# The adapter product of a fused feed-forward layer: one full-float32 matmul a tile becomes two matmuls on high and low parts

## The chip, the cores and the metric

The kernel runs on one core of one Trainium2 chip. The metric is the device time of one execution in microseconds (us), the median of three runs.

## The reference

The program is one transformer-like block for 128 requests of 32 tokens with 512 features. The change lies in its second half, the feed-forward part with a low-rank adapter for each request:

```python
# second half of reference(): x is (128, 32, 512), itok_B_0_23 picks one of 32 adapters a request
base_out = jnp.einsum('bti,oi->bto', x, W) + b
A  = lora_As[adapter_mapping]            # (B, 512, 16)
Bm = lora_Bs[adapter_mapping]            # (B, 16, 512)
lora_h   = jnp.einsum('bti,bir->btr', x, A)
lora_out = jnp.einsum('btr,bro->bto', lora_h, Bm)
y = base_out + lora_out * 2.0
...
w = (w_int - z_int[g_idx]).astype(scales.dtype) * scales[g_idx]     # 4-bit weights, 512 x 512
out = x + jnp.einsum('bsi,io->bso', y, w) + bias
```

The first half is a conditional mixing step and an attention layer; it is the same in both kernels.

## The kernel before

The first half ends at about 980 us. `ffn_weights` then folds the dequantised 4-bit matrix into W and into all 32 adapters' B, so that what is left for a tile of 128 tokens (4 requests) is x·C + (h masked)·(rows of B of its 4 requests) + a bias row. C is kept as a high part and a low part in the reduced format that TensorE takes in fast (float32r in the code, fp32r in the trace); the rows of B are stored as plain float32 in a scratch tensor in memory, `lora_bf`, by four transfers of SyncE (`b_out`, line 1115).

`feed_forward` then goes through 32 tiles, in rings of four buffers (q = 0..3) and in pairs (m = 0, 1). In the text "first" of a pair is p = 0 and "second" p = 1. Each engine has its own written-out order; the first ring (`body(0, True)`) and the last stand apart from the loop.

- TensorE, for a pair: `adapt` makes h for both tiles (16 matmuls, line 1334). Then `layer` for each tile: 12 matmuls x·C (lines 1347 to 1349), in their middle `turn`, the four transposes of the tile two further on (line 1322), and last the adapter product (line 1352), which takes `h_t` and `b_rows` in full float32 and adds the bias through a row of ones.
- ScalarE: `step` copies the transposed tile out of PSUM (line 1376) and makes its high part (line 1378). `exchange` loads the x tile four further on (line 1390), stores the finished tile (line 1385) and gathers one of the four requests' rows of B (line 1395). It stands behind the pair's second `step`.
- VectorE: `keep_own` masks h (line 1440), `split` makes the low part of x (line 1429), `finish` adds the residual (line 1448).
- GpSimd: `select` copies the four requests' A out of a table (line 1301).
- SyncE: gathers the other rows of B (line 1279), all four requests for the first ring and three from then on, each as one transfer of 16 rows.

ScalarE and SyncE enter `feed_forward` with a wait for the four stores of `lora_bf` (`b_stored`). The x tile that `turn` needs for tile n was loaded by the `exchange` of tile n - 4, and `turn` of tile n stands in the `layer` of tile n - 2.

Of the kernel before, what the change touches and what calls it, by code (L numbers as in the profile page):

```python
# [23 lines left out]
P = 128  # L24
# [14 lines left out]
R = 16  # L39
# [1004 lines left out]
def ffn_weights(nc, t, f, scratch):  # L1044
# [3 lines left out]
    with ExitStack() as ctx:  # L1048
# [19 lines left out]
        b_out = sb("b_out", [P, 4, D])  # L1068
# [22 lines left out]
        bias_done = sem("bias_done")  # L1091
        b_stored = f["b_stored"]
# [4 lines left out]
        @block.sync  # L1097
        def _(sp):
            wv = t["L0_cond2_W"].rearrange("(kk jh j) i -> jh kk j i", jh=2, j=4)
            for jh in range(2):  # L1100
                sp.dma_start(w_raw[jh * HP:(jh + 1) * HP, :, :], wv[jh]).then_inc(w_in, 16)
            sp.dma_start(lora_b[:, :, :], t["L0_cond2_lora_Bs"].rearrange("(m s) r o -> (s r) m o", m=4))\
                .then_inc(lora_in, 16)

            sp.dma_start(f["slots"][:, :], t["itok_B_0_23"].rearrange("(a b) -> a b", a=1)).then_inc(f["const_in"], 16)
            for half in range(2):
                sp.dma_start(f["mask"][64 * half:64 * half + 64, :], t["adapter_mask"]).then_inc(f["const_in"], 16)
            sp.dma_start(f["adapters"][:, :, :], t["L0_cond2_lora_As"].rearrange("s (p k) r -> p s (k r)", k=KB))\
                .then_inc(f["const_in"], 16)
            sp.wait_ge(f["x_stored"], 16 * NC)  # L1110
            for q in range(RING):
                sp.dma_start(f["x1"][q][:, :], x1_rows[q * P:(q + 1) * P, :]).then_inc(f["x1_in"][q], 16)
            for m in range(4):
                sp.wait_ge(mul_copied, 5 + m + 1)
                sp.dma_start(scratch["lora_bf"][m * P:(m + 1) * P, :], b_out[:, m, :]).then_inc(b_stored, 16)

        @block.vector
        def _(dve):
# [44 lines left out]
            for q in range(4):  # L1163
                ins = nc.vector.tensor_copy(f["b_rows"][q][64:65, :], b_row[64:65, :])
            ins.then_inc(bias_done, 1)
            for m in range(4):
                dve.wait_ge(mul_done, 6 + m)
                nc.vector.tensor_copy(b_out[:, m, :], b_ps[m][:, :]).then_inc(mul_copied, 1)

        @block.scalar  # L1170
        def _(act):
# [11 lines left out]
            for k in range(4):  # L1183
                act.wait_ge(mul_done, k + 1)
                nc.scalar.activation(f["c_hi"][:, k, :], mul_ps[k % 2][:, :], ACT.Copy).then_inc(c_hi_done, 1)

        @block.gpsimd
        def _(pool):

            for q in range(4):  # L1190
                nc.gpsimd.memset(f["b_rows"][q][64:128, :], 0.0).then_inc(f["rows_zero"], 1)
            for q in range(2):
                nc.gpsimd.memset(f["h_t"][q][64:128, :], 0.0).then_inc(f["rows_zero"], 1)
            pool.wait_ge(f["rows_zero"], 6)
            for q in range(2):
                nc.gpsimd.memset(f["h_t"][q][64:65, :], 1.0).then_inc(f["rows_zero"], 1)
            pool.wait_ge(f["rows_zero"], 8)
            pool.wait_ge(w_hi_done, 1)
            nc.gpsimd.tensor_tensor(w_lo[:, :, :], w_raw[:, :, :], w_hi[:, :, :].bitcast(F32), ALU.subtract)\
                .then_inc(w_lo_done, 1)  # L1200
# [39 lines left out]
def feed_forward(nc, t, f, scratch, out):  # L1240

    TURN_AT = 2
    with ExitStack() as ctx:
# [18 lines left out]
        h_masked = sem("h_masked")  # L1262
        f_done = sem("f_done")
# [8 lines left out]
        def _(sp):  # L1272
            sp.wait_ge(const_in, 64)

            def gather(n, q, batches):

                for b in range(batches):
                    s = sp.value_load(slots[0:1, bass.ds(n * BT + b, 1)], min_val=0, max_val=NSLOT - 1)
                    sp.dma_start(f["b_rows"][q][b * R:(b + 1) * R, :], scratch["lora_bf"][bass.ds(s * R, R), :])\
                        .then_inc(b_rows_in[q], 16)  # L1280
# [31 lines left out]
        def _(pe):  # L1312
# [25 lines left out]
            def layer(i, q, first, turn_next):  # L1338
# [11 lines left out]
                pe.wait_ge(h_masked, n + 1)  # L1350
                pe.wait_ge(b_rows_in[q], 64 * (i + 1))
                pe.matmul(f_ps[p][:, :], f["h_t"][p][:, :], f["b_rows"][q][:, :], start=False, stop=True).then_inc(f_done, 1)  # L1352
# [17 lines left out]
        def _(act):  # L1370
# [8 lines left out]

            def exchange(n, q, load_next=True):  # L1380
# [11 lines left out]
            def gather(n, q):  # L1392
                b = BT - 1
                s = act.value_load(slots[0:1, bass.ds(n * BT + b, 1)], min_val=0, max_val=NSLOT - 1)
                act.dma_start(f["b_rows"][q][b * R:(b + 1) * R, :], scratch["lora_bf"][bass.ds(s * R, R), :])\
                    .then_inc(b_rows_in[q], 16)
# [4 lines left out]
            def body(i, first, last=False):  # L1401

                for m in range(2):
                    step(i, 2 * m, first)
                    step(i, 2 * m + 1, first)
                    if m == 0 and not first:
                        for q in (2, 3):
                            exchange(RING * (i - 1) + q, q)
# [14 lines left out]
        def _(dve):  # L1423
# [8 lines left out]
            def keep_own(i, m, first):  # L1432
# [3 lines left out]
                for p in range(2):  # L1436
                    if not (first and m == 0):
                        dve.wait_ge(f_done, 2 * pair + p - 1)
                    rows = slice(64 * p, 64 * p + 64)
                    nc.vector.tensor_tensor(f["h_t"][p][0:64, :], h_ps[m][rows, :], mask[rows, :], ALU.mult)\  # L1440
                        .then_inc(h_masked, 1)

# [26 lines left out]
def build(nc, t, out):  # L1469
# [3 lines left out]
        "kc": dram("s_kc", [NTOK, KVR]), "x1": dram("s_x1", [NTOK, D]), "lora_bf": dram("s_lora_bf", [NSLOT * R, D]),  # L1473
    }
    with ExitStack() as outer:
# [10 lines left out]
        with ExitStack() as ctx:  # L1486
# [18 lines left out]
            "b_rows": [sb(f"b_rows{i}", [P, D]) for i in range(RING)],  # L1505
            "h_t": [sb(f"h_t{i}", [P, P]) for i in range(2)],
# [36 lines left out]
```

## Time and profile before

| | us |
|---|---|
| median of 3 runs (lowest to highest) | 1174.69 (1172.8 to 1177.21) |
| the profiled execution, its own time | 1177.66 |
| its span in the trace | 1175.5 |
| granted clock of TensorE, mean over the span | 0.975 of full |

The profiled execution is 3.0 us above the median. Its span is 2.2 us shorter than its time. All stretches below are microseconds from the start of that span. In the trace one full-float32 matmul of the adapter product is two records on TensorE.

### The profile page before, as it was taken

What the parts mean: (1) busy time and instruction counts of PE and PEld (TensorE: products, weight loads), DVE (VectorE), ACT (ScalarE), POOL (GpSimd) and SP (SyncE); (2) the same over time, 40 slices, a digit from 0 to 9 for tenths busy, and PEclk for the clock granted to TensorE, in tenths of its full rate; (3) what the DMA queues carried; (4) which work ended last, traced back from release to release, by engine and by line L of the source; (5) the groups of instructions that cost most, each with busy time, mean ns of one, the idle gap of its engine ahead of it and who ended that gap; (6) DMA issues with size and microseconds to landing.
All of it is one profiled execution on the core that took longest, in us unless ns stands there. A gap on an engine that the chain in (4) does not pass through costs nothing. (4 is left out here: it accounts for less than half of the span.)

```text
span 1175.5 us, 24712 instructions
## 1 busy us (share of the span) xinstructions
PE 1117.3 (95%) x8128; PEld 911.2 (78%) x8128; DVE 676.7 (58%) x1029; ACT 434.9 (37%) x866; POOL 264.2 (22%) x400
## 2 busy tenths in 40 slices
PE   5999986899999999999999999999999985799998
PEld 5888875787888888887888888887888863577776
DVE  2455545565766667666676676765766547333332
ACT  4777763332333324333333323333333313122221
POOL 3111102222222222322232222322232202122210
PEclk9999998899999999999999999999999996899999
DMA  7676721323213232232322322323223216144443
GB/s 206 201 212 215 219 79 50 81 64 93 81 49 98 62 91 80 58 99 54 91 80 65 99 57 81 88 66 100 71 57 97 57 49 164 50 141 135 138 146 108
DMA packets 89624, 118.40 MB, mean 101 GB/s; under 512 B 26731, under 2 KB 42738, under 8 KB 89462
## 3 DMA queue, kind: packets, MB, share of 16 engines
q1 hardware_dynamic: 80054, 101.33, 30.6%
q10 hardware_dynamic: 9536, 16.65, 4.6%
q8 instruction: 17, 0.28, 0.1%
q14 instruction: 17, 0.14, 0.0%
HBM read 60.25 MB, written 24.12 MB: 72 GB/s over the span
## 5 line engine op out<-in xcount | busy, mean ns | idle before, releaser
L921 POOL TENSOR_TENSOR rot<-rot_a,rot_b 128x512 f32<-128x512 f32 x128 | 192.8, 1517 | 599.2 <-DVE rot_b L951 599.2
L814 PE MATMUL o_ps<-n_hi,c_hi 128*128 128x512 f32 x512 | 210.0, 410 | 2.5 <-DVE c_lo L991 2.5
L816 PE MATMUL o_ps<-n_hi,c_lo 128*128 128x512 f32 x512 | 203.8, 398 | 0.0
L815 PE MATMUL o_ps<-n_lo,c_hi 128*128 128x512 f32 x512 | 203.6, 398 | 0.0
L991 DVE TENSOR_TENSOR c_lo<-bank,c_hi 128x1024 fp32r<-128x1024 f32 x64 | 78.4, 1225 | 157.0 <-ACT c_hi L886 157.0
L762 PE MATMUL bank<-q_split,w_hi 128*128 128x256 f32 x512 | 145.7, 285 | 2.9 <-PEq L70 2.9
L763 PE MATMUL bank<-q_split,w_lo 128*128 128x256 f32 x512 | 145.6, 284 | 0.0
L764 PE MATMUL bank<-q_split,w_hi 128*128 128x256 f32 x512 | 145.5, 284 | 0.0
L766 PE MATMUL bank<-q_split,w 128*128 128x256 f32 x512 | 145.4, 284 | 0.0
L765 PE MATMUL bank<-q_split,w 128*128 128x256 f32 x512 | 145.4, 284 | 0.0
L814 PEld LDWEIGHTS o_ps<-n_hi,c_hi 128*128 128x128 f32 x512 | 97.3, 190 | 46.5 <-issue 27.6
L890 ACT ACTIVATE soft<-soft 128x1024 f32<-128x1024 f32 x32 | 34.0, 1061 | 248.8 <-DVE soft L967 248.8
L871 ACT ACTIVATE heads<-bank 64x512 f32<-64x512 f32 x128 | 75.7, 591 | 134.6 <-PE bank L766 134.5
L886 ACT ACTIVATE c_hi<-bank 128x1024 fp32r<-128x1024 f32 x64 | 65.6, 1025 | 141.2 <-PE bank L799 77.2
L816 PEld LDWEIGHTS o_ps<-n_hi,c_lo 128*128 128x128 f32 x512 | 97.3, 190 | 23.1
L815 PEld LDWEIGHTS o_ps<-n_lo,c_hi 128*128 128x128 f32 x512 | 97.2, 190 | 19.2
L762 PEld LDWEIGHTS bank<-q_split,w_hi 128*128 128x128 f32 x512 | 98.7, 193 | 6.0 <-issue 4.6
L763 PEld LDWEIGHTS bank<-q_split,w_lo 128*128 128x128 f32 x512 | 98.8, 193 | 1.4
L764 PEld LDWEIGHTS bank<-q_split,w_hi 128*128 128x128 f32 x512 | 98.9, 193 | 0.0
L765 PEld LDWEIGHTS bank<-q_split,w 128*128 128x128 f32 x512 | 98.8, 193 | 0.0
L766 PEld LDWEIGHTS bank<-q_split,w 128*128 128x128 f32 x512 | 98.7, 193 | 0.0
L951 DVE TENSOR_TENSOR rot_a<-bank,tab 128x512 f32<-128x512 f32 x128 | 85.9, 671 | 21.3 <-PE bank L766 21.0
(156 smaller groups left out, 1882.4 us busy)
## 6 DMA issues: line engine op xcount, KB each, us to landing
heads<-rot SPq DMA_DIRECT2D x512, 64.0 KB, 2.0
x_in<-in_x SPq DMA_DIRECT2D x16, 512.0 KB, 6.0
wo<-in_L_attn_w_o SPq DMA_DIRECT2D x8, 1024.0 KB, 5.5
x_res<-in_x SPq DMA_DIRECT2D x16, 512.0 KB, 4.1
s_x<-x_out SPq DMA_DIRECT2D x16, 512.0 KB, 3.2
out<-y ACTq DMA_DIRECT2D x32, 256.0 KB, 3.2
x<-s_x ACTq DMA_DIRECT2D x28, 256.0 KB, 3.1
b_rows<-s_lora_bf SPq DMA_DIRECT2D x100, 32.0 KB, 2.1
```

What stands on the lines that cost most here:

```text
L762: pe.matmul(out, w["w0_hi"][:, cols], q_split[:, 0, :], start=True, stop=False)
L763: pe.matmul(out, w["w0_lo"][:, cols], q_split[:, 0, :], start=False, stop=False)
L764: pe.matmul(out, w["w0_hi"][:, cols], q_split[:, 1, :], start=False, stop=False)
L765: pe.matmul(out, w["w1"][:, cols], q_split[:, 2, :], start=False, stop=False)
L766: mm = pe.matmul(out, w["w1"][:, cols], q_split[:, 3, :], start=False, stop=True)
L814: pe.matmul(o_ps[:, tl, :], c_hi[:, j, toks], w["n_hi"][:, n, :], start=(n == 0), stop=False)
L815: pe.matmul(o_ps[:, tl, :], c_hi[:, j, toks], w["n_lo"][:, n, :], start=False, stop=False)
L816: mm = pe.matmul(o_ps[:, tl, :], c_lo[:, j, toks], w["n_hi"][:, n, :], start=False, stop=(n == 15))
L871: nc.scalar.activation(heads[0:64, 0:4:2, g, :], source[0:64, :, :], ACT.Copy)
L921: nc.gpsimd.tensor_tensor(rot[:, :, g, :], rot_a[g % 2][:, :, :], rot_b[g % 2][:, :, :], ALU.add).then_inc(rope_added, 1)
L951: ins = nc.vector.tensor_tensor(dst[:, :, :].rearrange("p x (b s) -> p x b s", s=S), src.unsqueeze(1).to_broadcast(both), tab[:, m, :, :]. ...
L991: nc.vector.tensor_tensor(view(c_lo), weighed[:, :, tl, :, :], view(c_hi).bitcast(F32), ALU.subtract).then_inc(c_lo_done, 1)
```

## The change

The scratch tensor holds each row of B twice, as a high and a low part (2 x 512), and so does `b_out`: ScalarE makes the high part out of PSUM, VectorE the low one. A gather brings both parts with one transfer of 16 rows of 4 KB. `b_rows[q]` has two planes: plane 1 has the low rows, the bias's high and low part in rows 64 and 96, and zeros. Plane 0 has the high rows in partitions 0 to 63, and a copy of them in 64 to 127 that ScalarE makes in a new step, `double`. VectorE makes of h: `h_own` (float32), its high part in `h_split[0:64]` and in `h_ones[0:64]`, and its low part in `h_split[64:128]`. The product is two matmuls in the reduced format: h_split with plane 0, h_ones with plane 1.

```diff
 # ffn_weights
-                sp.dma_start(scratch["lora_bf"][m * P:(m + 1) * P, :], b_out[:, m, :]).then_inc(b_stored, 16)
+                sp.dma_start(scratch["lora_bf"][m * P:(m + 1) * P, :, :], b_out[:, m, :, :].bitcast(F32)).then_inc(b_stored, 16)
...
             for q in range(4):
-                ins = nc.vector.tensor_copy(f["b_rows"][q][64:65, :], b_row[64:65, :])
+                ins = nc.vector.tensor_copy(f["b_rows"][q][64:65, 1, :], b_row[64:65, :])
+            ins.then_inc(bias_done, 1)
+            dve.wait_ge(bias_done, 1)
+            for q in range(4):
+                ins = nc.vector.tensor_tensor(f["b_rows"][q][96:97, 1, :], b_row[64:65, :],
+                                              f["b_rows"][q][64:65, 1, :].bitcast(F32), ALU.subtract)
             ins.then_inc(bias_done, 1)
             for m in range(4):
-                dve.wait_ge(mul_done, 6 + m)
-                nc.vector.tensor_copy(b_out[:, m, :], b_ps[m][:, :]).then_inc(mul_copied, 1)
+                dve.wait_ge(b_hi_done, m + 1)
+                nc.vector.tensor_tensor(b_out[:, m, 1, :], b_ps[m][:, :], b_out[:, m, 0, :].bitcast(F32), ALU.subtract)\
+                    .then_inc(mul_copied, 1)
...
+            for m in range(4):
+                act.wait_ge(mul_done, 6 + m)
+                nc.scalar.activation(b_out[:, m, 0, :], b_ps[m][:, :], ACT.Copy).then_inc(b_hi_done, 1)
 # feed_forward, SyncE (ScalarE's gather alike)
-                    sp.dma_start(f["b_rows"][q][b * R:(b + 1) * R, :], scratch["lora_bf"][bass.ds(s * R, R), :])\
-                        .then_inc(b_rows_in[q], 16)
+                    rows = scratch["lora_bf"][bass.ds(s * R, R), :, :]
+                    sp.dma_start(f["b_rows"][q][b * R:(b + 1) * R, :, :].bitcast(F32), rows).then_inc(b_rows_in[q], 16)
 # TensorE
-                pe.wait_ge(h_masked, n + 1)
+                pe.wait_ge(h_split_done, n + 1)
+                pe.wait_ge(h_ones_done, n + 1)
                 pe.wait_ge(b_rows_in[q], 64 * (i + 1))
-                pe.matmul(f_ps[p][:, :], f["h_t"][p][:, :], f["b_rows"][q][:, :], start=False, stop=True).then_inc(f_done, 1)
+                pe.wait_ge(b_doubled, n + 1)
+                pe.matmul(f_ps[p][:, :], f["h_split"][p][:, :], f["b_rows"][q][:, 0, :], start=False, stop=False)
+                pe.matmul(f_ps[p][:, :], f["h_ones"][p][:, :], f["b_rows"][q][:, 1, :], start=False, stop=True)\
+                    .then_inc(f_done, 1)
 # ScalarE
+            def double(i, q):
+
+                act.wait_ge(b_rows_in[q], 64 * (i + 1))
+                nc.scalar.activation(f["b_rows"][q][64:128, 0, :], f["b_rows"][q][0:64, 0, :], ACT.Copy).then_inc(b_doubled, 1)
...
                     step(i, 2 * m, first)
                     step(i, 2 * m + 1, first)
+                    double(i, 2 * m)
+                    double(i, 2 * m + 1)
                     if m == 0 and not first:
 # VectorE
-                    nc.vector.tensor_tensor(f["h_t"][p][0:64, :], h_ps[m][rows, :], mask[rows, :], ALU.mult)\
+                    split, ones = f["h_split"][p], f["h_ones"][p]
+                    nc.vector.tensor_tensor(f["h_own"][p][:, :], h_ps[m][rows, :], mask[rows, :], ALU.mult)\
                         .then_inc(h_masked, 1)
+                    nc.vector.tensor_tensor(split[0:64, :], h_ps[m][rows, :], mask[rows, :], ALU.mult).then_inc(h_hi_done, 1)
+                    nc.vector.tensor_tensor(ones[0:64, :], h_ps[m][rows, :], mask[rows, :], ALU.mult).then_inc(h_ones_done, 1)
+                    dve.wait_ge(h_masked, 2 * pair + p + 1)
+                    dve.wait_ge(h_hi_done, 2 * pair + p + 1)
+                    nc.vector.tensor_tensor(split[64:128, :], f["h_own"][p][:, :], split[0:64, :].bitcast(F32), ALU.subtract)\
+                        .then_inc(h_split_done, 1)
```

Where the change puts its instructions is read from each engine's program (a line, the operation, what it writes and reads, its shape, and in brackets the semaphores that it waits for). First ScalarE in the first ring, second pair, before:

```order
L1376 ACTIVATE xt<-xt_ps 128x512 [waits x1_turned]
L1378 ACTIVATE xt_hi<-xt 128x512 [waits xt_copied]
L1376 ACTIVATE xt<-xt_ps 128x512 [waits x1_turned]
L1378 ACTIVATE xt_hi<-xt 128x512 [waits xt_copied]
L1390 DMA x_0<-s_x 128x512 [waits y_done]
L1385 DMA out<-y 128x512
```

The same place in the changed kernel:

```order
L1395 ACTIVATE xt<-xt_ps 128x512 [waits x1_turned]
L1397 ACTIVATE xt_hi<-xt 128x512 [waits xt_copied]
L1395 ACTIVATE xt<-xt_ps 128x512 [waits x1_turned]
L1397 ACTIVATE xt_hi<-xt 128x512 [waits xt_copied]
L1402 ACTIVATE b_rows<-b_rows 64x512 [waits b_rows_in2]
L1402 ACTIVATE b_rows<-b_rows 64x512 [waits b_rows_in3]
L1414 DMA x_0<-s_x 128x512 [waits y_done]
L1409 DMA out<-y 128x512
```

The load of x (line 1390, now 1414) came to stand behind two copies that wait for the gathered rows of the ring's third and fourth tile (`b_rows_in2`, `b_rows_in3`).

Second, ScalarE inside the loop, the second half of its body, in the changed kernel (ISA and REGISTER_ALU are work of the engine's sequencer):

```order
L1395 ACTIVATE xt<-xt_ps 128x512 [waits f_done,x1_turned]
L1397 ACTIVATE xt_hi<-xt 128x512 [waits xt_copied]
L1402 ACTIVATE b_rows<-b_rows 64x512 [waits b_rows_in2]
L1402 ACTIVATE b_rows<-b_rows 64x512 [waits b_rows_in3]
L1414 ISA [waits y_done]
L1414 DMA x_0<-s_x 128x512
```

Before, the rows of line 1402 were not there, and the load (line 1390) followed the high part of x (line 1378) at once. The loop's first half is alike, with `b_rows_in0` and `b_rows_in1` and one ISA more ahead of the copies.

Third, VectorE at the head of a pair in the loop, before:

```order
L1438 ISA [waits h_done]
L1440 TENSOR_TENSOR h_t<-h_ps,mask 64x128 [waits f_done] x2
L1426 ISA
L1428 REGISTER_ALU [waits xt_hi_done]
L1429 TENSOR_TENSOR xt_lo<-xt,xt_hi 128x512 [waits f_done]
```

And in the changed kernel, for the first tile of the pair (the second tile's are the same):

```order
L1464 ISA [waits h_done]
L1468 TENSOR_TENSOR h_own<-h_ps,mask 64x128 [waits h_split_done,f_done]
L1470 TENSOR_TENSOR h_split<-h_ps,mask 64x128
L1471 TENSOR_TENSOR h_ones<-h_ps,mask 64x128
L1472 REGISTER_ALU
L1474 TENSOR_TENSOR h_split<-h_own,h_split 64x128 [waits h_hi_done,h_masked]
```

One masking product of a tile became three and a subtraction, ahead of the pair's work on x (line 1429).

## Rows read from the trace of the kernel before

**Rows 1.** Busy by stretch: PE, PEld, DVE, ACT, POOL, granted clock, DMA share, GB/s.

```profile
1015.00:1019.00 4.00, 0.00 (x0) 0.00 (x0) 1.39 (x2) 1.52 (x3) 1.69 (x6) 0.50 0.09 27
1019.00:1025.00 6.00, 5.83 (x27) 4.84 (x28) 0.58 (x2) 0.11 (x1) 1.91 (x9) 0.50 0.13 34
1040.00:1150.00 110.00, 110.00 (x610) 81.23 (x609) 39.41 (x71) 28.31 (x47) 22.42 (x93) 1.00 0.49 144
```

**Rows 2.** Chain that ended last, one pair of the loop: start, length, what.

```profile
1085.41 0.47 PE xt_ps L1322 x4
...
1087.04 0.23 PE f_ps L1349
1087.27 0.86 PE f_ps L1352 x2
1088.13 1.02 PE h_ps L1334 x16
...
1090.74 0.47 PE xt_ps L1322 x4
```

**Rows 3.** Groups by line and shape, 1030 to 1160: busy us, mean ns | idle before.

```profile
L1378 ACT ACTIVATE xt_hi<-xt 128x512 fp32r<-128x512 f32 x28 | 17.7, 632 | 0.9
L1440 DVE TENSOR_TENSOR h_t<-h_ps,mask 64x128 f32<-64x128 f32 x28 | 8.1, 288 | 6.4 <-PE h_ps L1334 6.0
```

**Rows 4.** Timeline of one pair: start, length, engine, line, work [idle before].

```profile
1084.15 0.69 DVE L1448 TENSOR_TENSOR y<-f_ps,x 128x512 f32<-128x512 f32 x1 [0.16 <-PE f_ps L1352]
1085.92 0.60 ACT L1376 ACTIVATE xt<-xt_ps 128x512 f32<-128x512 f32 x1 [2.74 <-PE xt_ps L1322]
1086.55 0.63 ACT L1378 ACTIVATE xt_hi<-xt 128x512 fp32r<-128x512 f32 x1
1086.69 0.34 ACTq L1390 DMA_DIRECT2D x<-s_x  x1
1090.35 0.68 PEld L1322 LDWEIGHTS xt_ps<-ident_f,x 128*128 128x128 f32 x4
```

**Rows 5.** Line 1390 on ScalarE's sequencer, 1086 to 1088; then landing times, 1040 to 1150.

```profile
L1390 ACTq FUSED_REGOPS  x1: 52/52/52, 1086.6 to 1086.6; - x1
...
DMA to landing us min/median/max: 2.6/3.0/3.6
```

**Rows 6.** VectorE, 1079.8 to 1080.3: lines 1440 and 1426, first and last start.

```profile
L1440 DVE TENSOR_TENSOR h_t<-h_ps,mask x2: 283/288/293, 1079.9 to 1080.2; 64x128 f32<-64x128 f32 x2
L1426 DVEq FUSED_REGOPS  x1: 46/46/46, 1079.9 to 1079.9; - x1
```

**Rows 7.** SyncE's waits, 1040 to 1150: total us, times, longest.

```profile
SPq L1278 <- PE f_ps L1352: 15.1, 19, 1.3
```

**Rows 8.** Timeline of the start of the feed-forward part.

```profile
1006.74 5.65 SPq L1115 DMA_DIRECT2D s_lora_bf<-b_out  x4
1011.34 0.69 DVE L1168 COPY b_out<-sc_ps 128x512 f32<-128x512 f32 x1 [1.12 <-PE sc_ps L1236]
1014.14 0.60 ACT L1376 ACTIVATE xt<-xt_ps 128x512 f32<-128x512 f32 x1 [13.23 <-DMA s_lora_bf<-b_out]
1015.16 19.03 SPq L1279 DMA_DIRECT2D b_rows<-s_lora_bf  x17
1019.17 1.97 PE L1334 MATMUL h_ps<-xt,lora_a 128*64 128x128 f32 x16 [4.97 <-POOL lora_a L1301]
```

**Rows 9.** The page, part 6: a store of 512 KB in 128 partitions, us to landing.

```profile
s_x<-x_out SPq DMA_DIRECT2D x16, 512.0 KB, 3.2
```

**Rows 10.** Line 1279 on SyncE, 1015.0 to 1029.6: first and last start, and landing.

```profile
L1279 SPq DMA_DIRECT2D b_rows<-s_lora_bf x14: 315/315/357, 1015.2 to 1029.3; - x14
...
DMA to landing us min/median/max: 1.7/1.7/2.5
```

**Rows 11.** Chain: the first x tile that an exchange loads is turned.

```profile
1034.06 0.47 PE xt_ps L1322 x4
```

**Rows 12.** TensorE by stretch around an earlier pause (as Rows 1, TensorE alone).

```profile
167.50:170.50 3.00, 0.06 (x2) 1.00 0.45 131
172.00:175.20 3.20, 3.20 (x17) 0.50 0.02 5
```

More of the change, by code:

```diff
@@ L1067, in ffn_weights @@
         bt_lo = sb("bt_lo", [P, 4, 4, P], F32R)
-        b_out = sb("b_out", [P, 4, D])
+        b_out = sb("b_out", [P, 4, 2, D], F32R)
         z_ps = [ps(f"z_ps{i}", [P, D]) for i in range(2)]
@@ L1091, in ffn_weights @@
         bias_done = sem("bias_done")
+        b_hi_done = sem("b_hi_done")
         b_stored = f["b_stored"]
@@ L1190, in _ @@
             for q in range(4):
-                nc.gpsimd.memset(f["b_rows"][q][64:128, :], 0.0).then_inc(f["rows_zero"], 1)
+                nc.gpsimd.memset(f["b_rows"][q][64:128, 1, :].bitcast(F32), 0.0).then_inc(f["rows_zero"], 1)
             for q in range(2):
-                nc.gpsimd.memset(f["h_t"][q][64:128, :], 0.0).then_inc(f["rows_zero"], 1)
+                nc.gpsimd.memset(f["h_ones"][q][64:128, :].bitcast(F32), 0.0).then_inc(f["rows_zero"], 1)
             pool.wait_ge(f["rows_zero"], 6)
             for q in range(2):
-                nc.gpsimd.memset(f["h_t"][q][64:65, :], 1.0).then_inc(f["rows_zero"], 1)
-            pool.wait_ge(f["rows_zero"], 8)
+                for one in (64, 96):
+                    nc.gpsimd.memset(f["h_ones"][q][one:one + 1, :].bitcast(F32), 1.0).then_inc(f["rows_zero"], 1)
+            pool.wait_ge(f["rows_zero"], 10)
             pool.wait_ge(w_hi_done, 1)
@@ L1262, in feed_forward @@
         h_masked = sem("h_masked")
+        h_hi_done = sem("h_hi_done")
+        h_ones_done = sem("h_ones_done")
+        b_doubled = sem("b_doubled")
+        h_split_done = sem("h_split_done")
         f_done = sem("f_done")
@@ L1394, in gather @@
                 s = act.value_load(slots[0:1, bass.ds(n * BT + b, 1)], min_val=0, max_val=NSLOT - 1)
-                act.dma_start(f["b_rows"][q][b * R:(b + 1) * R, :], scratch["lora_bf"][bass.ds(s * R, R), :])\
-                    .then_inc(b_rows_in[q], 16)
+                rows = scratch["lora_bf"][bass.ds(s * R, R), :, :]
+                act.dma_start(f["b_rows"][q][b * R:(b + 1) * R, :, :].bitcast(F32), rows).then_inc(b_rows_in[q], 16)
             act.wait_ge(const_in, 64)
@@ L1438, in keep_own @@
                         dve.wait_ge(f_done, 2 * pair + p - 1)
+                        dve.wait_ge(h_split_done, 2 * pair + p - 1)
                     rows = slice(64 * p, 64 * p + 64)
-                    nc.vector.tensor_tensor(f["h_t"][p][0:64, :], h_ps[m][rows, :], mask[rows, :], ALU.mult)\
+                    split, ones = f["h_split"][p], f["h_ones"][p]
+                    nc.vector.tensor_tensor(f["h_own"][p][:, :], h_ps[m][rows, :], mask[rows, :], ALU.mult)\
                         .then_inc(h_masked, 1)
+                    nc.vector.tensor_tensor(split[0:64, :], h_ps[m][rows, :], mask[rows, :], ALU.mult).then_inc(h_hi_done, 1)
[4 more added lines that the diff above has]
+                        .then_inc(h_split_done, 1)
             def finish(i, q, first):
@@ L1472, in build @@
         "q_t0": dram("s_q_t0", [P, NTOK]), "q_t1": dram("s_q_t1", [QR1, NTOK]), "k_t": dram("s_k_t", [P, NTOK]),
-        "kc": dram("s_kc", [NTOK, KVR]), "x1": dram("s_x1", [NTOK, D]), "lora_bf": dram("s_lora_bf", [NSLOT * R, D]),
+        "kc": dram("s_kc", [NTOK, KVR]), "x1": dram("s_x1", [NTOK, D]),
+        "lora_bf": nc.dram_tensor("s_lora_bf", [NSLOT * R, 2, D], F32).ap(),
     }
@@ L1504, in build @@
             "c_hi": sb("fc_hi", [P, KB, D], F32R), "c_lo": sb("fc_lo", [P, KB, D], F32R),
-            "b_rows": [sb(f"b_rows{i}", [P, D]) for i in range(RING)],
-            "h_t": [sb(f"h_t{i}", [P, P]) for i in range(2)],
+            "b_rows": [sb(f"b_rows{i}", [P, 2, D], F32R) for i in range(RING)],
+            "h_own": [sb(f"h_own{i}", [64, P]) for i in range(2)],
+            "h_split": [sb(f"h_split{i}", [P, P], F32R) for i in range(2)],
+            "h_ones": [sb(f"h_ones{i}", [P, P], F32R) for i in range(2)],
             "slots": sb("slots", [1, B], I32), "mask": sb("mask", [P, P]),
```

## The prediction

> **What bounds the kernel now.** The change lies in the feed-forward part, so I first read busy time by stretch. In the loop TensorE is busy for 110.0 of 110 us at the full granted clock, while VectorE has 39.4, ScalarE 28.3 and GpSimd 22.4 [rows 1]. The chain that ended last says the same: in the loop it is TensorE from matmul to matmul, without a wait. A pair costs, in the chain, 16 matmuls for h (1.02 us), and for each tile 12 fast matmuls of 0.23 us, the transposes (0.47 us) and the adapter product (0.86 us) [rows 2]. From one pair's second turn (1085.41) to the next pair's first (1090.74) it takes 5.33 us [rows 2]. So whatever is taken off TensorE in the loop is gained, until another wait takes its place. Ahead of the loop it is different: from 1015 to 1019 TensorE does nothing, and until 1025 its clock is at half [rows 1].
>
> **What is removed.** The product of two records, 0.86 us a tile, becomes two fast matmuls of the size of line 1349, each 0.23 us: 0.46 us [rows 2]. That is 0.40 us a tile, 0.8 us a pair. For 30 tiles (2 to 31) it is 11.9 us; tiles 0 and 1 are counted in the start, below.
>
> **What VectorE gets.** For each tile three operations more of 64x128, 0.29 us each [rows 3]. For the first tile of a pair the parts are ready about 4 x 0.32 = 1.3 us after h, for the second about 2.6 us. TensorE needs the first after 12 matmuls and a turn (some 3.3 us), the second some 3.7 us later. VectorE's work for a pair rises from 3.3 us (2 x 0.29 and 4 x 0.69 [rows 3, 4]) to 5.1, where TensorE's is at least 1.02 + 2 x (12 x 0.23 + 0.47 + 0.46) = 8.4. The operations lie beside matmuls and I cost them at nothing. Without that cover it would be 1.3 us a pair.
>
> **What ScalarE gets, in the loop.** Two copies a pair. No row has 64x512 from SBUF to SBUF; the nearest is 0.63 us for the high part of x [rows 3], and I take that. ScalarE has the time, but the copies stand ahead of the x load (line 1390), and that load has little room. In the timeline it is issued at 1086.69, and the transposes that need it load their first weights at 1090.35 [rows 4], 3.66 us later. It takes 2.6 to 3.6 us to land, median 3.0 [rows 5]. Room: 0.7 us at the median. The change shortens TensorE's way between the two by 0.40 us, since one adapter product lies there. The question is what the copies add. The load is an order of the sequencer. On VectorE the sequencer was already at line 1426 at 1079.9 while the second product of line 1440, which stands ahead of it, started only at 1080.2 [rows 6]. So a sequencer goes past an operation whose waits are met and that only queues. If ScalarE does too, the copies cost only their passing on. No row prices that; it lies between nothing and 0.3 us (the gap in rows 6), and I take 0.15. Gathers of twice the bytes may slow the load's landing by another 0.15 us (bounds nothing and 0.3, by the spread of its landings). Then the room is 0.66 - 0.40 - 0.15 - 0.15, about nothing, and with the spread of landings I put a stall of 0.1 us (0 to 0.2) at the first turn of each of 13 pairs: **1.3 us** lost. SyncE's gathers still fit: it waited 15.1 us in 110 [rows 7], in which some 24 tiles go (a tile is now half of 1.02 + 2 x 4.09), so 0.6 us a tile, more than the 0.40 us by which a tile gets shorter.
>
> **What the start gets.** Here I see the price that decides. In the first ring SyncE issues all 16 gathers one by one. ScalarE now stands in front of the load of tile 4's x until the copies for tiles 2 and 3 have passed, and the last of those waits for the 16th gather. Would it let the load pass? At 1084.84 the finished tile that the load waits for was there [rows 4]; yet its first sequencer work is at 1086.6 [rows 5], when the high part of x, ahead of it, had got its own wait and started at 1086.55 [rows 4]. So an operation whose semaphore is missing holds the sequencer. The working:
> - The last store of b_out is issued at 1012.06 (1006.74 + 5.65 - 0.33) [rows 8]. ScalarE's high part (0.60 us from PSUM [rows 4], and some 0.06 for the handover) goes ahead of VectorE's 0.69: 1012.72. The four low parts of the bias, 4 x 0.69 us on VectorE, delay the first stores, but are made up before the last. A store of 512 KB lands after 3.2 us [rows 9]: 1015.9, where ScalarE was let go at 1014.14 [rows 8], +1.8 (from +0.7, if only the copy counts, to +2.9, if the four stores queue).
> - The first gather is issued 1.0 us later (as 1015.16 after 1014.14), the next ones every 1.085 us (14.1 us for 13 steps [rows 10]): the 16th at 1016.9 + 16.3 = 1033.2. It lands after 1.7 us (up to 2.5) [rows 10]: 1034.9.
> - The load of x follows 0.25 us later, lands after 3.0: 1038.2. The chain shows the turn 0.39 us behind its first weight load (1090.74 against 1090.35 [rows 2, 4]): 1038.6. Before it was at 1034.06 [rows 11]. So **4.5 us** are lost (3.3 to 6.0).
> - TensorE would have been there at about 1034, so it pauses for some 4.7 us. After the 4.97 us pause it ran 5.83 us of work at clock 0.50 [rows 1, 8], which cost half of it, 2.9 us; after a pause of 2.9 us it ran 3.2 us at 0.50 [rows 12], which cost 1.6. I take **2.4 us** (0 to 2.9).
>
> A rule of the Trainium skill speaks against the hold. Its page "Perfetto Trace Analysis", section "DVE / Act Engine Instruction", has such an instruction wait for its semaphores in a queue of its own, while the sequencer is ready to fetch the next one. By that rule the copies would hold nothing at the start and the 4.5 and 2.4 us would fall away; 1086.6 against 1084.84 does not look like it, so the sum goes by the rows, and the rule is a rival.
>
> **The sum.** -11.9 + 4.5 + 2.4 + 1.3 = -3.5 us. The profiled execution took 1177.66 us (span 1175.5 and 2.2 around it), and would take 1174.2. It lies 3.0 us over the median of the runs, so against the median I forecast 1174.69 - 3.5 = **1171 us**. With all bounds the low way (-11.9 + 3.3) it is 1166, the high way (-11.9 + 6.0 + 2.9 + 2.6) 1174.3.
>
> **Rivals.**
> 1. *The start does not hold.* ScalarE's sequencer passes copies that still wait, so x of tile 4 comes as before. All 32 tiles give 12.7 us, the later b_out costs 0.7, the loop 1.3: -10.7, 1164 us. For it speaks the second product of VectorE that was passed [rows 6]; but its wait was met. Against it speaks 1086.6. The skill's rule above is this rival. Chance 0.15.
> 2. *The copies hold the load in every pair (slower).* If the sequencer gets no further than the operation that runs, the load waits until the second copy has started, 2 x 0.63 = 1.26 us later in place of 0.15. The stall is then 1.26 + 0.40 + 0.15 - 0.66 = 1.15 us, for 13 pairs 15 us in place of 1.3: -3.5 + 13.7 = +10.2, 1185 us. It decides from a stall of 0.38 us a pair on, where the sum is nothing. For it: only VectorE was seen to go past a queued operation, and by one. Chance 0.15.
> 3. *The gathers come too late in the loop,* or VectorE's parts do, so that the product waits. SyncE's 0.6 us of wait a tile and VectorE's 5.1 of 8.4 us speak against it; if it ate the loop's whole gain, the start's 4.5 and 2.4 us would be left: 1182 us. Chance 0.04.
>
> **How the numbers follow.** The forecast case has 0.66. A difference of 0.5%, 5.9 us, is about what a measurement of this kernel can tell from no change: faster is below 1168.8, slower above 1180.6. The forecast case alone runs from 1166 to 1175, about a quarter of it below 1168.8. Faster: 0.15 + 0.17 = 0.32. Slower: rival 2, and 0.03 for what I have not priced: 0.18. The rest, 0.50, is no change. The range reaches down to take in rival 1, and up past the forecast case to where slower begins; rivals 2 and 3 stay out: 1162 to 1180.
>
> **What would show it.** In the changed kernel the chain should show two matmuls of 0.23 us in place of the 0.86. ScalarE should issue the load of tile 4's x near 1035, behind the 16th gather; TensorE should idle ahead of that turn for 4 to 5 us and run at clock 0.50 for some microseconds after it. In the loop the load should be issued about 0.3 us after the high part of x starts, and TensorE should wait for x by 0 to 0.2 us a pair. I am wrong if the load is issued ahead of the 16th gather's landing (rival 1), if it waits for the copies to run (rival 2), or if TensorE waits for parts of h or for the copies themselves.

## The result and the profile after

| | before | changed |
|---|---|---|
| median of 20 runs each (lowest to highest), us | 1174.9 (1172.6 to 1178.3) | 1173.14 (1168.11 to 1175.42) |
| ratio to before, 95% interval | | 0.9972 [0.9962, 0.9981] |
| span of the profiled execution, us | 1175.5 | 1171.3 |

By the ratio, which goes over all the runs, the changed kernel is 0.28% faster, about 3.3 us, which is within the 0.5% of no change; the sum had said 3.5. (The medians alone lie 1.8 us apart; the runs of the kernel before scatter over 5.7 us, those of the changed one over 7.3.) The two profiled executions differ by 4.2 us, but in the changed one the attention layer, which is the same code, ended 1.8 us sooner. So parts are compared from events inside the second half: from the start of the first `adapt` to the end of the span it was 156.3 us before (1175.49 - 1019.17 [rows 8]), and is now 152.6 (1171.29 - 1018.66). This measure leaves one cost of the change out: the first `adapt` starts 9.07 us after the last matmul of `ffn_weights` (1018.66 - 1009.59), where it was 7.87 (1019.17 - 1011.30). The line of the first `adapt`:

```profile
1018.66 1.97 PE L1349 MATMUL h_ps<-xt,lora_a 128*64 128x128 f32 x16 [5.55 <-POOL lora_a L1316]
```

First the loop. Busy by stretch of the changed kernel (columns as [rows 1]):

```profile
1032.20:1038.50 6.30, 0.00 (x0) 0.00 (x0) 0.46 (x2) 0.63 (x1) 1.63 (x7) 0.90 0.51 144
1038.50:1044.00 5.50, 5.42 (x15) 4.46 (x16) 1.38 (x2) 1.23 (x2) 0.00 (x0) 0.50 0.44 140
1045.00:1155.00 110.00, 109.78 (x665) 87.91 (x664) 59.01 (x154) 45.70 (x76) 25.48 (x96) 1.00 0.61 180
```

In the last row TensorE is still the bound: 109.78 of 110 us at the full clock. VectorE has risen from 39.4 to 59.0 us and ScalarE from 28.3 to 45.7, both far from full. The chain of one pair (as [rows 2]) shows the two short matmuls in place of the 0.86, and 4.94 us from second turn to the next pair's first (1093.53 - 1088.59), where it was 5.33. That is 0.39 us less for one adapter product. From the start of the fifth pair's `adapt` to the end it takes 106.4 us (1171.29 - 1064.87), where it was 115.8 (1175.49 - 1059.72): 9.35 us less for 24 tiles. The chain:

```profile
1088.59 0.47 PE xt_ps L1337 x4
...
1090.46 0.23 PE f_ps L1369
...
1090.91 1.02 PE h_ps L1349 x16
...
1093.53 0.47 PE xt_ps L1337 x4
```

ScalarE in that pair (timeline, as [rows 4]) issues the x load 0.15 us after the high part of x has started, and 0.50 us before the first of the two copies ahead of it starts. The first weights of that tile are read 3.25 us later (1093.13), where it was 3.66:

```profile
1089.73 0.63 ACT L1397 ACTIVATE xt_hi<-xt 128x512 fp32r<-128x512 f32 x1
1089.88 0.34 ACTq L1414 DMA_DIRECT2D x<-s_x  x1
1090.38 0.63 ACT L1402 ACTIVATE b_rows<-b_rows 64x512 fp32r<-64x512 f32 x1
...
1093.13 0.68 PEld L1337 LDWEIGHTS xt_ps<-ident_f,x 128*128 128x128 f32 x4
```

For that load over the stretch 1045 to 1155 the trace gives who waited (total us, times) and the landing (as [rows 5]). In some 13 pairs the weight loads of the turn (PEld) wait 1.2 us for it, and landing rose from 3.0 to 3.3 us at the median:

```profile
  PEld xt_ps L1337: 1.2, 4
...
DMA to landing us min/median/max: 2.9/3.3/4.5
```

The new work, by line (as [rows 3]; 1045 to 1155), is as long as it was taken to be:

```profile
L1402 ACT ACTIVATE b_rows<-b_rows 64x512 fp32r<-64x512 f32 x26 | 15.0, 621 | 0.3
L1474 DVE TENSOR_TENSOR h_split<-h_own,h_split 64x128 fp32r<-64x128 f32 x26 | 7.5, 288 | 0.8
```

So the loop gives what was expected of it. The start takes most of it back: the first two rows by stretch show TensorE with nothing to do from 1032.2 to 1038.5, then at half clock. The chain there (start, length, what) runs from SyncE's 16th gather over ScalarE's copy and the x load to the turn of tile 4:

```profile
1032.23 2.04 DMA b_rows<-s_lora_bf
1034.28 0.02 issue
1034.30 0.01 ACT b_rows L1402
1034.31 4.23 DMA x<-s_x
1038.54 0.04 issue
1038.58 1.13 PE xt_ps L1337 x4
```

ScalarE's timeline shows the same from its side. The high part of x, behind which the load stood before, starts at 1028.39; the last copy waits 4.11 us for the gathered rows, and 0.01 us after it starts the load is issued:

```profile
1014.18 0.60 ACT L1395 ACTIVATE xt<-xt_ps 128x512 f32<-128x512 f32 x1 [3.96 <-DMA s_lora_bf<-b_out]
...
1028.39 0.63 ACT L1397 ACTIVATE xt_hi<-xt 128x512 fp32r<-128x512 f32 x1
1029.57 0.63 ACT L1402 ACTIVATE b_rows<-b_rows 64x512 fp32r<-64x512 f32 x1 [0.55 <-DMA b_rows<-s_lora_bf]
1034.30 0.63 ACT L1402 ACTIVATE b_rows<-b_rows 64x512 fp32r<-64x512 f32 x1 [4.11 <-DMA b_rows<-s_lora_bf]
1034.31 0.40 ACTq L1414 DMA_DIRECT2D x<-s_x  x1
```

### The profile page after: what moved, and what is told of

The parts are those of the page before. It is cut to its first block and busy times, and to the rows that moved or that the text cites. A ratio compares the mean times of both kernels' runs of the same rounds, so it can differ in the third digit from the quotient of the medians.

```text
span 1171.3 us, 24977 instructions
## 1 busy us (share of the span) xinstructions
PE 1105.7 (94%) x8128; PEld 910.5 (78%) x8128; DVE 700.0 (60%) x1129; ACT 456.0 (39%) x902; POOL 267.0 (23%) x402
```

## The experiments

Theory 1 is the prediction's: each tile saves 0.40 us, the copies cost nothing by themselves, and what is missing is one hold at the start, where an x load stands behind copies that wait for rows, with the clock's fall after it. The rivals are that the copies or VectorE's parts cost in every pair, or that the start's gap has another cause. The last column is from the first `adapt` to the end of the span, in the profiled run; it leaves the first half's scatter out, and it is empty where spare matmuls ahead of the first `adapt` put its start off.

| kernel | median us | ratio to before, interval | adapt to end |
|---|---|---|---|
| exchange ahead of copies, first ring | 1171.34 | 0.9964 [0.9951, 0.9977] | 151.4 |
| no copies | 1166.13 | 0.9922 [0.9903, 0.9942] | 142.7 |
| pause filled with matmuls | 1169.94 | 0.995 [0.9935, 0.9965] | 148.6 |
| before, with the hold | 1180.3 | 1.0044 [1.0029, 1.006] | 161.0 |
| exchange ahead of copies, everywhere | 1168.02 | 0.9935 [0.9919, 0.995] | 147.5 |
| ... and first pause filled | 1169.57 | 0.9953 [0.9935, 0.9971] | |
| high rows gathered twice | 1197.3 | 1.0184 [1.0165, 1.0202] | 177.2 |
| VectorE with more work | 1173.3 | 0.9975 [0.9963, 0.9986] | 153.1 |
| first ring's gathers shared | 1164.73 | 0.9909 [0.9894, 0.9925] | 145.5 |
| shared, exchange ahead everywhere | 1166.0 | 0.9921 [0.9907, 0.9934] | 143.9 |
| shared, ahead, first pause filled | 1163.7 | 0.9901 [0.9886, 0.9916] | |
| before, shared, first pause filled | 1172.08 | 0.9977 [0.9965, 0.9989] | 153.6 |

**The load ahead of the copies in the first ring.** Only there, the copies move behind the exchange:

```diff
-                    double(i, 2 * m)
-                    double(i, 2 * m + 1)
+                    if not (first and m == 1):
+                        double(i, 2 * m)
+                        double(i, 2 * m + 1)
...
                             exchange(RING * i + q, q, not last)
+                    if first and m == 1:
+                        double(i, 2)
+                        double(i, 3)
```

> The changed kernel, only that in the first ring's second pair ScalarE's exchange (x loads of tiles 4 and 5, stores, gathers) stands ahead of the two copies that wait for the gathered rows; in the loop nothing is changed. Theory 1 (the loop gives about 0.74 us a pair, and the start takes back most of it: x of tile 4 comes 6.3 us late, and TensorE then runs at half clock for 5 to 6 us): the pause of 6.4 us ahead of the turn of tile 4 is gone, and with it 6.3 us and some 2.5 us of clock: 1173.1 - 8.8 = 1164.3 us (1163 to 1166). Theory 2 (the start's pause is made up later anyway, and the small gain is what the loop gives after its new waits): 1172 to 1174 us.

It took 1171.3 us, so theory 1's 1164 missed. The gap ahead of tile 4 was gone, and a gap of 4.5 us stood ahead of the turn of tile 6. The chain of this kernel tells why:

```profile
1039.23 2.02 DMA b_rows<-s_lora_bf
1041.28 0.05 ACT b_rows L1402
1041.37 0.06 ACTq L1414
1041.52 3.57 DMA x<-s_x
1045.13 1.13 PE xt_ps L1337 x4
```

The same hold one step on: SyncE comes to the second ring's gathers only after the first's 16, and the copies of tiles 4 and 5 hold the load of tile 6. The expectation had looked at one queue position and not at the next one.

**No copies.** The copies and their waits go, and rows 64 to 127 of plane 0 stay zero, so the low part of h times the high rows is left out.

```diff
-                    double(i, 2 * m)
-                    double(i, 2 * m + 1)
...
-                pe.wait_ge(b_doubled, n + 1)
```

> The changed kernel without ScalarE's copies of the high rows: rows 64 to 127 of plane 0 are set to zero once, so the product of the high rows with the low part of h is left out; TensorE's matmuls are the same. Theory 1 (the copies cost only by the hold at the start, and nothing in the loop): the same as the kernel with the load ahead of the copies in the first ring, 1163 to 1166 us, and within 2 us of that run. Theory 2 (the copies also cost in the loop, on ScalarE, at the x load): lower than that run by more than 3 us, 1161 or less.

1166.1 us. ScalarE issues tile 4's load at 1028.41, as soon as the high part of x has started, 5.9 us sooner than the changed kernel, and TensorE has no gap from there on:

```profile
1028.41 0.63 ACT L1396 ACTIVATE xt_hi<-xt 128x512 fp32r<-128x512 f32 x1
1028.41 0.40 ACTq L1413 DMA_DIRECT2D x<-s_x  x1
```

From the first adapt it takes 13.6 us less than before, and 9.9 less than the changed kernel, in which the gap (6.4) and the half clock after it (half of 5.42 us, 2.7) make 9.1. The medians differ by less, 7 us: this kernel's profiled execution took 1163.27 us, 2.9 below its median, and its six runs go from 1162.5 to 1169.4. In the loop the copies cost little: from the fifth pair's `adapt` to the end it takes 106.0 us without them (1161.50 - 1055.47) and 106.4 with them. The expectation had also put this kernel within 2 us of the one above. It is 5.2 us faster, since the one above still had a hold.

**The pause filled.** 22 spare 128x512 matmuls ahead of the turn of tile 4:

```diff
                     if k == TURN_AT and turn_next:
+                        if first and q == 2:
+                            for _ in range(22):
+                                pe.matmul(pad_ps[:, :], xt_hi[q][:, 0, :], f["c_hi"][:, 0, :], start=True, stop=True)
                         turn(*turn_next)
```

> The changed kernel with 22 more matmuls of 128x512 (about 5.1 us at the full clock) into a PSUM tile that nothing reads, ahead of the turn of tile 4, where TensorE would pause for 6.4 us. The hold of the x load stays. Theory 1 (the pause costs twice: by its length and by the half clock after it, on 5.4 us of work): the clock stays full, the matmuls hide in the pause, 2.7 us are won: 1170.4 us (1169 to 1172). Theory 2 (the half clock costs nothing, as the next x loads would have held TensorE anyway): 1173 us (1172.5 to 1174.5).

1169.9 us, as expected. The clock stays up (busy by stretch):

```profile
1038.00:1044.00 6.00, 6.00 (x32) 4.81 (x32) 1.88 (x3) 2.97 (x5) 0.00 (x0) 1.00 0.56 166
```

From the first adapt it gains 4.0 us, of which 1.1 is not the clock's: x landed after 3.09 us here and after 4.23 in the changed kernel.

**The hold put into the kernel before.** ScalarE waits for the fourth tile's rows ahead of the first ring's exchange, with no copy:

```diff
+                    if first and m == 1:
+                        act.wait_ge(b_rows_in[3], 64)
                     if m == 1:
```

> The kernel before, only that in the first ring's second pair ScalarE waits for the gathered rows of tile 3 ahead of its exchange: the hold alone, with none of the change. In the trace of before the rows of tile 3 were there at 1035.8, the load would be issued at 1036.0 in place of 1029.9 and land 3 to 4.2 us later, so the turn of tile 4 would be at 1039.5 to 1040.5 in place of 1033.9. Theory 1: 5.5 to 6.5 us, and 2.5 for the half clock: 1174.9 + 8.5 = 1183.4 us (1181 to 1185). Theory 2 (such a pause at the start is made up later): 1175 to 1177 us.

It took 1180.3 us, 5.2 over before by the ratio: slower, as expected, and just under the range of 1181 to 1185. The mechanism is there by itself, without any of the change's work, but smaller: the load is issued at 1030.64 and the gap is 3.06 us (1030.59 to 1033.65), since in the kernel before the gathers begin earlier (3.9 us after the last matmul of `ffn_weights`, 1012.01 - 1008.16, against 5.6 in the changed kernel, 1015.19 - 1009.59) and the x load landed in 2.97 us. The clock falls after this shorter gap too, to 0.50 for part of this stretch:

```profile
1034.00:1039.00 5.00, 5.00 (x16) 3.35 (x15) 1.39 (x2) 1.23 (x2) 0.71 (x3) 0.66 0.53 146
```

**The exchange ahead of the copies in every pair.**

```diff
-                    double(i, 2 * m)
-                    double(i, 2 * m + 1)
                     if m == 0 and not first:
...
                             exchange(RING * i + q, q, not last)
+                    double(i, 2 * m)
+                    double(i, 2 * m + 1)
```

> The changed kernel with its 32 copies kept, but in every pair the exchange (x load, store of out, gather) stands ahead of the two copies on ScalarE's queue, and not in the first ring alone. Theory 1 (all that the copies cost is that a copy waiting for its rows stands ahead of x loads, in the first ring for tile 4 and, once that is mended, in the second ring for tile 6): no gap of more than 1 us on TensorE after the first product, no half clock after about 1023, and the time of the kernel without copies, 1166 us (1165 to 1168). Rival A (the copies also cost by themselves: ScalarE's time, SBUF traffic, or because they now stand behind some 2.4 us of transfer issues and the products wait for them): 1170 us or more, with products that wait for the copies in every pair. Rival B (the hold moves again, to a third ring): a gap of 4 us one ring later and 1171 us.

1168.0 us, at the edge of what theory 1 gave. No load stands behind a copy, and still three gaps are left between 1038 and 1046 (0.56, 1.33 and 0.17 us), one of them above the 1 us that was expected at most. ScalarE's timeline shows that now the steps of tiles 4 and 5 stand behind the copies:

```profile
1033.04 0.63 ACT L1402 ACTIVATE b_rows<-b_rows 64x512 fp32r<-64x512 f32 x1 [3.88 <-issue]
1036.59 0.63 ACT L1402 ACTIVATE b_rows<-b_rows 64x512 fp32r<-64x512 f32 x1 [2.92 <-DMA b_rows<-s_lora_bf]
1037.25 0.60 ACT L1395 ACTIVATE xt<-xt_ps 128x512 f32<-128x512 f32 x1
```

In every order something stands behind a copy, so it is the lateness of the 16th gather that has to go.

**And the first pause filled.** 22 spare matmuls behind the first two turns.

```diff
             turn(0, 0, True)
             turn(0, 1, True)
+            for _ in range(22):
+                pe.matmul(pad_ps[:, :], f["c_hi"][:, 0, 0:P], f["c_hi"][:, 0, :], start=True, stop=True)
             body(0, True)
```

> The same order as in the kernel with the exchange always ahead, and 22 spare 128x512 matmuls behind the first two turns, in the pause ahead of the first adapt, so that TensorE is busy there (their result is not used). If the half clock after that pause costs what its windows say (in the kernel without copies the clock is half from 1018.85 to about 1023.3, 4.5 us of work at half speed), the gain on the kernel with the exchange always ahead is 2.2 us: 1164 us (1163 to 1165.5) if that one takes 1166. Rival: the pause's end is set by something the spare matmuls delay, or the clock falls all the same: no gain, or a loss of up to 1 us.

No gain (1169.6 us; the intervals of the two overlap): the rival. The stretch from 1018.5 ran at full clock, as meant. But the rows came no earlier, so the gaps grew to 3.7 us (1.02, 0.60 and 2.11), and behind the last the clock fell again. The spare matmuls also ended too late: the first `adapt` started 10.06 us after the last matmul of `ffn_weights` (1019.42 - 1009.36), and 9.11 without them (1018.82 - 1009.71), which takes about 1 us of the gain away. By stretch:

```profile
1018.50:1024.00 5.50, 5.50 (x38) 4.38 (x37) 1.96 (x8) 0.63 (x1) 1.89 (x8) 1.00 0.22 51
...
1043.60:1047.00 3.40, 3.35 (x10) 2.81 (x11) 0.00 (x0) 2.22 (x4) 0.99 (x5) 0.55 0.77 242
```

**The high rows gathered twice.** The on-chip copy is undone and a second transfer fills the other 64 partitions (on ScalarE's queue alike):

```diff
                     sp.dma_start(f["b_rows"][q][b * R:(b + 1) * R, :, :].bitcast(F32), rows).then_inc(b_rows_in[q], 16)
+                    sp.dma_start(f["b_rows"][q][64 + b * R:64 + (b + 1) * R, 0, :].bitcast(F32), rows[:, 0, :]).then_inc(b_rows_in[q], 16)
...
-                    double(i, 2 * m)
-                    double(i, 2 * m + 1)
```

> The on-chip copy undone: the high rows are gathered a second time, by a second DMA into the other 64 partitions, so ScalarE makes no copy and waits for none; the two packed matmuls and VectorE's parts stay. Theory 1: ScalarE's queue holds nothing, but SyncE issues 3 more gathers a tile. SyncE waits only 16.8 us of 110 in the changed kernel, that is 3.7 us of work in a tile of 4.36; three more issues of about 0.4 us make 4.9, so the loop is bound by SyncE: about 0.4 us a tile over 28 tiles, 11 us, and the first 16 gathers end some 6 us later. About 1180 us (1175 to 1188), slower than before. Rival (copy and second gather are worth the same, as SyncE's issues run ahead): 1166 us, the time of the kernel without copies.

1197.3 us: slower, as theory 1 had it, and by 9 us more than its range. SyncE waits for nothing any more in 1045 to 1155, and the product waits for its rows (group by line; the wait stands behind the bar):

```profile
L1369 PE MATMUL f_ps<-b_rows,h_split 128*128 128x512 f32 x20 | 9.2, 462 | 14.8 <-DMA b_rows<-s_lora_bf 14.8
```

Late pairs come every 10.6 us (gaps end at 1102.42 and 1113.04, and so on) in place of 8.7, so each of the six gathers of a pair takes SyncE 1.76 us with its double. The changed kernel's 76 gathers took (110 - 16.8) / 76 = 1.23. A second issue thus costs 0.5 us, not the 0.4 assumed, and there are three a tile.

**VectorE with more work.** Three spare masking products more for each tile, ahead of `h_ones`.

```diff
...
+                    for s in range(3):
+                        nc.vector.tensor_tensor(spare[p][s][:, :], h_ps[m][rows, :], mask[rows, :], ALU.mult).then_inc(spare_done, 1)
                     nc.vector.tensor_tensor(ones[0:64, :], h_ps[m][rows, :], mask[rows, :], ALU.mult).then_inc(h_ones_done, 1)
```

> The changed kernel with three spare masking products more for each tile on VectorE (their results are not used): 6 more in a pair, each as long as the one it makes already. Theory 1 (VectorE is busy 59 of 110 us and has room): the changed kernel's time, 1173 us (1172 to 1175). Rival 3 of the prediction (VectorE's parts of h are what the products wait for): 6 spare products of about 0.25 us in a pair, at least half of them on the path, 15 pairs: 1173 + 11 = 1184 us or more.

1173.3 us, the changed kernel's time, with 72 spare products of 0.28 us in 110. So VectorE's parts of h are covered, as the prediction costed them:

```profile
L1476 DVE TENSOR_TENSOR spare<-h_ps,mask 64x128 f32<-64x128 f32 x72 | 16.5, 283 | 0.0
```

**The first ring's gathers shared.** ScalarE, idle there, issues the fourth request's rows of each of the first four tiles; the changed order of copies and exchange stays.

```diff
             for q in range(RING):
-                gather(q, q, BT)
+                gather(q, q, BT - 1)
...
                     step(i, 2 * m + 1, first)
+                    if first and m == 0:
+                        for q in range(RING):
+                            gather(q, q)
```

> The changed kernel with its order of copies and exchange kept, but of the first ring's 16 gathers ScalarE issues four (one for each tile, after the first two steps, when it is idle), so SyncE has 12. Theory 1 (the start hold is the time that SyncE takes to issue 16 gathers, since the last copy waits for the 16th): SyncE's last one is issued four times 1.14 us earlier, 4.5 us, and lands near 1029.5; the copies then end near 1030.5, the x load of tile 4 lands near 1034.5, and the gap ahead of that turn shrinks from 6.4 to about 2 us. Gain 4 us, and 2.6 us more if the clock does not fall after the shorter gap: 1167 us (1165.5 to 1169.5). Rival (the hold is set by something else than the count of gathers on one queue, such as the DMA rings' traffic): gap unchanged, 1173 us.

1164.7 us, 10.7 under before, and just below the range that theory 1 gave: the turn of tile 4 now waits only 0.55 us (1034.36 to 1034.91), where about 2 were expected, and the clock does not fall after it. The chain has the same links as in the changed kernel:

```profile
1029.87 2.02 DMA b_rows<-s_lora_bf
1031.91 2.96 DMA x<-s_x
1034.91 0.75 PE xt_ps L1337 x4
```

**Shared, with the exchange ahead.** The two edits together.

> The exchange ahead of the copies in every pair and the first ring's gathers shared (12 on SyncE, 4 on ScalarE). In the kernel with the exchange ahead alone three gaps of 2.1 us in all stayed between 1038 and 1046, since steps stand behind copies that wait for the 16th gather. Theory 1: these go, and the time is that of the kernel without copies, 1166 us (1164.5 to 1167). Rival (ScalarE's four gathers delay its own steps or the exchange): 1168 us or more.

1166.0 us, as expected, and from the first adapt 143.9 us without a gap. Against sharing alone there is no difference that the runs show (intervals overlap): once the rows come in time, putting the loads first gains nothing. In the loop it is not the better order either: in the profiled runs, from the fifth pair's `adapt` to the end, this kernel takes 107.3 us (1162.27 - 1054.97), and 106.3 with the copies first (1166.34 - 1060.02).

**Shared, ahead and the first pause filled.**

> As before with shared gathers and the exchange ahead of the copies, and 22 spare matmuls in the pause ahead of the first adapt. With 16 gathers on SyncE those gave nothing (1169.6 against 1168.0 us), though the first adapt then ran at full clock: the chain went through SyncE's gathers, and the gap came back behind them. Theory 1: with the gathers out of the way the 2.2 us of the clock show: 1163.8 us (1162.5 to 1165.5). Rival (the chain stays with the rows): no gain on the kernel without the spare matmuls.

1163.7 us, the fastest, 1.0% under before. The first adapt runs at full clock:

```profile
1011.81 1.21 PE L1338 MATMUL xt_ps<-ident_f,x 128*128 128x128 f32 x8 [2.32 <-PEq L1048]
1012.77 6.86 PE L1385 MATMUL pad_ps<-fc_hi 128*128 128x512 f32 x22
1019.56 1.09 PE L1350 MATMUL h_ps<-xt,lora_a 128*64 128x128 f32 x16
```

Its interval overlaps that of sharing alone, so the last microsecond is not shown to be a gain.

**A control.** The same two additions, sharing and filling, in the kernel before.

> A control: the kernel before, with the two additions of the last kernel that need nothing of the change (four of the first ring's gathers on ScalarE, 22 spare matmuls in the pause ahead of the first adapt). Theory 1 (the sharing of the gathers only takes away the copies' wait, which the kernel before does not have): only the clock's part shows, about 2 us, 1173 us (1172 to 1174.5), so of the 11.5 us that the last kernel gains on before some 9 are the change's. Rival (the sharing and the warming would have helped the kernel before as much): 1167 us or less.

0.9977, some 2.7 us. So of the last kernel's gain 0.9901 - 0.9977, 0.76% or 8.9 us, belongs to the change in its mended order, and the control's 2.7 us do not. In the control the first adapt takes 1.03 us, where it took 1.97 [rows 8], as the filling would have it; sharing alone was not tried in the kernel before.

## Why the prediction was right, and where its sizes were off

- **The product.** 0.40 us a tile was the term; the chain shows 0.39. Where nothing holds the start, the part from the first adapt is 12.4 us shorter than before (156.3 - 143.9, shared and ahead), against 32 x 0.40 = 12.8. So nearly the whole gain is there, of which the later first `adapt` takes 1.2 us back (9.09 us after the last matmul of `ffn_weights`, 1018.42 - 1009.34, against 7.87).
- **VectorE at nothing.** Right: more work on VectorE costs nothing that the runs show.
- **The copies in the loop.** Taken as 0.15 us before the load; they cost nothing there, since the load is issued 0.15 us after the high part of x starts, where it was 0.14 [rows 4]. ScalarE's sequencer went past two copies that only queued: the load was issued at 1089.88, and they started at 1090.38 and 1090.92. Landing was to rise by 0.15 and rose by 0.3. The 1.3 us for stalls are 1.2 in the trace, as waits of weight loads. Without any copies these waits are still 0.9 and the loop is only 0.4 us shorter, so the copies have the smaller part in them. Rival 2 (1185 us) is out.
- **The start's hold.** The mechanism was the one named, link by link, but its price was too small. Counted from the last matmul of `ffn_weights`, the turn of tile 4 came after 22.8 us before (1034.06 - 1011.30) and after 29.0 now (1038.58 - 1009.59): 6.2 more, not 4.5, and just over the upper bound of 6.0. The late release of ScalarE is as forecast (4.6 us from that matmul, 1014.18 - 1009.59, and 1015.9 - 1011.30 in the working), and so is the first gather. The gathers then came every 1.14 us (1015.19 to 1032.23 in 15 steps), not 1.085: +0.7. That is not the larger rows' doing. The working took the pace of the first 13 steps of before for all 15, and the steps behind them were longer there too: over 16 steps the mean is 1.17 us before (19.03 - 0.32 us for 17 gathers [rows 8, 10]) and 1.15 now. The 16th landed after 2.04 us, not 1.7: +0.3. The x load landed after 4.23 us, not 3.0: +1.2. Issue and turn took 0.55 less. So the term mis-sized is the hold at the start, most of all by the landing of the one load and then by the gathers' steps. Why that load took 4.23 us stays open; the same load took 2.96 to 3.09 in three experiments. TensorE paused for 6.40 us, where 4 to 5 were forecast. Line 1295 on SyncE, 1014 to 1034, has the gathers (count, durations, first and last start; landing):

```profile
L1295 SPq DMA_DIRECT2D b_rows<-s_lora_bf x17: 315/316/624, 1015.2 to 1033.6; - x17
...
DMA to landing us min/median/max: 2.0/2.0/2.4
```

- **The half clock.** 2.4 us taken; 5.42 us of work ran at 0.50, which costs 2.7, and filling the pause gave about 2.9.
- **The sum.** From the turn of tile 4 to the end the prediction gave -11.9 + 2.4 + 1.3 = -8.2, and the traces give 132.7 - 141.4 = -8.7. The four terms add up to -3.7; the -3.5 in the text is a slip of 0.2. The start was under-priced by 1.7 and the rest gave 0.5 more than forecast, which makes -2.5 in the trace (6.2 - 8.7); the runs have -3.3. The sum came out near because the errors partly cancel, which is luck. The median forecast, 1171 us, is 2.1 below the one measured.
- **Rival 1.** Its time, 1164 us, is what the kernel takes when the hold is really gone (1164.7 and 1166.0). But the changed kernel's sequencer did not pass the waiting copy: the load was issued at 1034.31, with the copy that got its rows at 1034.30, and at 1028.41 where there were no copies. The rule of the Trainium skill that stood behind this rival (page "Perfetto Trace Analysis", section "DVE / Act Engine Instruction") has the sequencer ready for the next instruction while one waits for its semaphores; here the trace disagrees with it for a wait that is not met.
- **Rival 3** is out as well: in the loop no wait of the products for rows or for parts of h stands in the trace. SyncE still had room, as its waits (as [rows 7]; 1045 to 1155) show:

```profile
SPq L1293 <- PE f_ps L1370: 16.8, 20, 1.5
```

## What to carry to other kernels

Work that is free by its engine's busy time can still be dear by its place in a queue: ask of a new operation with a semaphore what stands behind it, at the start of a pipeline above all, where, as here, one queue fetches everything at once. Moving the operation back in the queue only handed the hold to the next thing behind it; making what it waits for come sooner (here four of 16 gathers on an idle queue) took the hold away. Where two parts of a change have opposite signs, a run that removes the one shows the worth of the other, and a control on the kernel before shows what the mending alone is worth.

## What the runs showed of the hardware

- The x load that TensorE waited for at the start landed after 4.23 us in the changed kernel, and after 3.57, 3.09, 2.97 and 2.96 in experiments, the same 128x512 each time.
- The clock fell to 0.50 after pauses of TensorE of 6.40 us (the changed kernel), 4.49 and 3.06. Once it fell after 2.11 us, with pauses of 1.02 and 0.60 ahead of it; after 1.33, with 0.56 ahead of it, it did not.
- A gather of 16 rows landed after 2.0 us with rows of 4 KB and after 1.7 with rows of 2 KB (medians at the start). SyncE's step from one gather to the next did not get longer: over the first 16 its mean was 1.15 us with 4 KB and 1.17 with 2 KB [rows 8].
- On ScalarE a load behind a copy that lacked its rows was issued 0.01 us after the copy started (1034.31 and 1034.30); behind copies that only queued it was issued 0.50 us ahead of the first (1089.88 and 1090.38).
